# A two-layer decoder: spreads padded to 128x128, identity products between steps, and the loop over groups written out

**Trace summary.** The page is one execution under the profiler, slowest core; times in us unless marked ns, Lnnn a source line. Parts: engine busy times, 40 slices in busy tenths (PEclk is TensorE's granted clock), DMA queues, the critical chain, the costliest instruction groups (busy, mean ns, idle before and its releaser), DMA issues. The chain is left out here.

```text
span 2394.8 us, 48783 instructions
## 1 busy us (share of the span) xinstructions
PE 2016.1 (84%) x18208; PEld 1301.9 (54%) x18208; DVE 1353.1 (57%) x3215; ACT 981.3 (41%) x1719; POOL 453.6 (19%) x659
## 2 busy tenths in 40 slices
PE   6788789987899778997789978998789987899594
PEld 3456456654566445664456645566455654566352
DVE  3434745656456564667546575465745656456555
ACT  3333445334453344524544335443354434444161
POOL 4102221023110321104211132112221023110021
PEclk7579755986559775698557875588755887559755
DMA  5000000000000000000000000000000000000000
GB/s 176 1 1 1 1 2 2 1 13 1 2 2 1 13 1 2 2 13 1 2 1 2 13 1 2 2 2 13 2 2 2 1 13 1 2 2 1 5 2 5
DMA packets 14698, 18.58 MB, mean 8 GB/s; under 512 B 1000, under 2 KB 11656, under 8 KB 14056
## 3 DMA queue, kind: packets, MB, share of 16 engines
q1 hardware_dynamic: 14440, 15.13, 2.1%
HBM read 13.03 MB, written 2.10 MB: 6 GB/s over the span
## 5 line engine op out<-in xcount | busy, mean ns | idle before, releaser
L783 ACT ACTIVATE hit<-ps,keys 96x512 bf16<-96x512 f32 x536 | 361.8, 683 | 209.1 <-PE ps L450 177.9
L450 PEld LDWEIGHTS ps<-tab,hit 96*128 96x128 bf16 x7680 | 332.4, 111 | 161.4 <-issue 157.8
L450 PE MATMUL ps<-uT,pick 96*96 96x512 f16 x640 | 395.7, 621 | 17.4 <-ACT hit L783 11.9
L450 PE MATMUL ps<-tab,hit 96*128 96x32 bf16 x7680 | 328.9, 191 | 0.0
L697 ACT COPY PT<-ps 128x512 f32<-128x512 f32 (+1 forms) x256 | 149.2, 583 | 418.5 <-PE ps L497 417.2
L497 PE MATMUL ps<-early,Pq 128*77 128x128 f32 (+1 forms) x1024 | 259.5, 401 | 62.0 <-ACT PT L697 42.9
L450 PE MATMUL ps<-KM,qT 32*128 32x308 f32 (+1 forms) x512 | 180.9, 795 | 151.1 <-DVE Pq L984 71.9
L1185 DVE TENSOR_TENSOR scratch<-ps,w 128x320 f32<-128x320 f32 x256 | 124.9, 490 | 321.0 <-PE ps L450 320.9
L901 POOL TENSOR_TENSOR scratch<-scratch 128x160 f32<-128x160 f32 x256 | 142.7, 559 | 762.0 <-DVE scratch L1185 762.0
L497 PEld LDWEIGHTS ps<-early,Pq 128*77 128x77 f32 (+1 forms) x1024 | 172.8, 211 | 193.1 <-issue 102.2
L450 PE MATMUL ps<-xT,w_fc 128*128 128x512 f32 x512 | 246.0, 619 | 21.2 <-ACT hT L755 21.2
(11 more groups left out here) (164 smaller groups left out, 2502.9 us busy)
## 6 DMA issues: line engine op xcount, KB each, us to landing
xin<-in_x_dram SPq DMA_DIRECT2D x8, 256.0 KB, 4.1
w_fc<-in_L_ffn_fc_w_dram SPq DMA_DIRECT2D x1, 2048.0 KB, 22.6
out_dram<-xs SPq DMA_DIRECT2D x16, 128.0 KB, 2.3
late<-in_late_dram SPq DMA_DIRECT2D x1, 1453.0 KB, 11.6
ctxin<-in_ctx_dram SPq DMA_DIRECT2D x8, 154.0 KB
hT<-in_mask_BxS_if_dram SPq DMA_DIRECT2D x1, 1232.0 KB, 13.2
bias<-in_c_bias_dram SPq DMA_DIRECT2D x1, 1024.0 KB, 8.5
pick<-in_c_pick_dram SPq DMA_DIRECT2D x1, 720.0 KB, 18.0
```

The lines of the kernel that those rows point to most:

```text
L450: return pe.matmul(o, lhsT, rhs, start=start, stop=stop, skip_group_check=shared)
L783: act.activation(hit[:, j % NHIT, :], ap(("hit", j))[0:NKP, :], ACT.Relu, bias=hitbias[:, :]).then_inc(em(("hit", j)), 1)
```

**Starting point.**

| | us |
|---|---|
| median of 3 runs | 2389.74 (2384.09 to 2393.06) |
| the profiled execution, its own time | 2396.67 |
| its span in the trace | 2394.8 |
| TensorE busy | 2016.1 (84%) |
| VectorE busy | 1353.1 (57%) |
| ScalarE busy | 981.3 (41%) |
| GpSimd busy | 453.6 (19%) |
| mean granted TensorE clock | 0.704 |

**Reference program.**

```python
x = ln(x + attn_alibi(x))            # 16 heads of 8, causal, softmax
x = ln(x + cross_attn(x, ctx))       # 77 keys, softmax
x = ln(x + moe_gelu_top2(x))         # 8 experts, 128 -> 512 -> 128
x = ln(x + linear_attn(x))           # elu + 1
x = ln(x + sampled_attn(ctx, x))     # 5 sampled places for each head and token:
    # i0 = floor(ix); dx = ix - i0
    # sk = 0.5 * ((1 - dx) * K[i0] + dx * K[i0 + 1]), sv likewise from V
    # softmax over the 5 samples of q . sk, times sv
x = ln(x + spiking_ffn(x))           # relu squared, 5 steps
```

**Modification.** The two arrays of the spread, `pick` and `uT`, get 128 rows and `pick` 128 columns, zero where they are new; the spread writes 128 rows of its bank, of which 96 are read as before. `keep_busy` multiplies the identity with itself: after each chunk of attention but the last of a sequence, into the unused third quarter of the PV bank (one product, three in the first attention from step 12 on), and ahead of the wait for two layer norms (four and six products), into the bank that the transposition then overwrites. The loop becomes straight code.

```diff
--- before.py
+++ after.py
@@ -33,6 +33,9 @@
 EPS = 1e-5
 VN = 3
 VECTOR_ROW = range(2, H - 1)
+BUSY = (1, 1)
+BUSY_LATE = 3
+BUSY_NORM = {1: 4, 2: 6}
 START = (0, 0)
 CHAIN = (55, 77)
 
@@ -227,9 +230,8 @@
                         second(gy, step)
 
             both(START, None)
-            if G > 1:
-                with eng.Fori(0, G - 1, 1) as i:
-                    both((i, 1), (i, 0))
+            for n in range(1, G):
+                both((0, n), (0, n - 1))
             both(None, (0, G - 1))
 
 
@@ -267,7 +269,7 @@
         w3_proj = sb("w3_proj", [P, NE, NF, D])
         w5_off = sb("w5_off", [D, P])
         bias1 = sb("bias1", [P, H, P])
-        pick = sb("pick", [NKP, HHS, NKP], F16)
+        pick = sb("pick", [P, HHS, P], F16)
         qscale1 = sb("qscale1", [P, 1])
         qbias1 = sb("qbias1", [P, 1])
         zero = sb("zero", [P, D])
@@ -325,7 +327,7 @@
         tab = sb("tab", [NKP, B, 3, H, 4 * E], BF16)
         q5 = sb("q5", [P, H, B, E])
         w01 = sb("w01", [P, B, HS, 2])
-        uT = sb("uT", [NKP, 2, T], F16)
+        uT = sb("uT", [P, 2, T], F16)
         NHIT = 2 * NS
         hit = sb("hit", [NKP, NHIT, T], BF16)
         o5 = sb("o5", [P, B, D])
@@ -448,6 +450,11 @@
         def _(pe):
             def mm(o, lhsT, rhs, start=True, stop=True, shared=False):
                 return pe.matmul(o, lhsT, rhs, start=start, stop=stop, skip_group_check=shared)
+
+            def keep_busy(o, n, start):
+
+                for _ in range(n):
+                    mm(o, ident[:, :], ident[:, :], start=start, shared=not start)
 
             def transpose_x(g, s, src):
                 pe.wait_ge(em(("xT", s)), bank_free(g, ("xT", s)))
@@ -512,6 +519,8 @@
                                    start=(t == 0 and c == 0), stop=(c == NCH - 1), shared=True)
                     if c == NCH - 1:
                         m.then_inc(wr(name), 1)
+                    else:
+                        keep_busy(ap(name)[:, 2 * P:3 * P], BUSY[s - 1] if s == 2 or i < 12 else BUSY_LATE, False)
 
             def first(g, step):
                 if step == ("a1", 0) and g is START:
@@ -535,6 +544,8 @@
                     project(g, "k2T", w2_k[:, :], cT[:, :, 1:1 + NKEY])
                     project_rows(g, "v2", w2_v[:, :], lambda b: cT[:, b, 1:1 + NKP], D, NKP)
                 elif step == "xT1":
+                    pe.wait_ge(em(("xT", 1)), bank_free(g, ("xT", 1)))
+                    keep_busy(ap(("xT", 1))[:, 0:P], BUSY_NORM[1], True)
                     pe.wait_ge(ln_ready.sem, ln_ready.at(g, 1))
                     transpose_x(g, 1, xs)
                 elif step == "prep2":
@@ -542,6 +553,8 @@
                     project(g, "q2T", w2_q[:, :], xT[:, :])
                     pe.wait_ge(em("q2T"), product_read(g, "q2T"))
                 elif step == "xT2":
+                    pe.wait_ge(em(("xT", 2)), bank_free(g, ("xT", 2)))
+                    keep_busy(ap(("xT", 2))[:, 0:P], BUSY_NORM[2], True)
                     pe.wait_ge(ln_ready.sem, ln_ready.at(g, 2))
                     transpose_x(g, 2, xs)
                 elif step == "gates":
@@ -578,7 +591,7 @@
             def spread(g, j):
 
                 pe.wait_ge(em(("hit", j)), bank_free(g, ("hit", j)))
-                mm(ap(("hit", j))[0:NKP, :], pick[:, j % HHS, :], uT[:, j // HHS, :]).then_inc(wr(("hit", j)), 1)
+                mm(ap(("hit", j)), pick[:, j % HHS, :], uT[:, j // HHS, :]).then_inc(wr(("hit", j)), 1)
 
             def gather(g, h, p, n):
 
@@ -1309,10 +1322,10 @@
     rel = q[None, :] - q[:, None]
     bias = np.where(rel[:, None, :] <= 0, slopes[None, :, None] * rel[:, None, :], np.float32(-1e30))
     key = np.arange(NKP) - 1 - NCTR
-    pick = np.zeros((NKP, HHS, NKP), np.float16)
+    pick = np.zeros((P, HHS, P), np.float16)
     for j in range(HHS):
-        pick[j, j, :] = 2 * key
-        pick[HHS + j, j, :] = -1
+        pick[j, j, 0:NKP] = 2 * key
+        pick[HHS + j, j, 0:NKP] = -1
     head = np.arange(D) // E
     block = (head[:, None] == head[None, :]).astype(np.float32)
     return {
```

**Outcome.** The kernel now needs 3.9% less time.

The changed kernel takes 2289.47 us in the median of four runs (2286.62 to 2313.52), the kernel before beside it 2389.35 us: 0.961 of the time, 95% interval 0.954 to 0.967. The range held, but it ended 64 us above the point predicted.

A forecast was written before the change was run, and what follows sets the result against it. The prediction took TensorE to bound most of the kernel, busy 84% of the span, at half clock in the heads. Its sum: 2390 - 190 (clock lift) + 45 (products) - 20 (loop) = 2225 us, range 2090 to 2410 us.

The forecast's parts named there:

- the shapes: In the sampling heads: 96x96 spreads, 32-column gathers and 32-row scores, not idling, looked like what holds the clock at 0.50.
- The size of the lift: Saving from a higher TensorE clock in the heads' stretch: 225 us over eight groups if full, about 190 if in part.
- a full lift: Heads' stretch: TensorE's 106 us would halve at full clock, but 85 us expected; 28 us less per group, 225 over eight.
- a lift in part: Clock lifted only partly, as the stretch at 0.67 before: about 190 us saved, the first attention's share included.
- The 113 us of a group of 276 us: Length taken for the heads' stretch in each group; TensorE's work there was 0.94 x 113 = 106 us.
- ScalarE and VectorE bind: Heads' stretch at full clock: ScalarE, 0.68 us per hit row, and VectorE limit it, with waits between; 85 us expected.
- The same duration at a given clock: Sampling heads: a 128x128 spread keeps the same 512 columns, so lasts as long as a 96x96 one at equal clock.
- The products: 368 identity products, 46 per group, 0.23 us each at full clock: 85 us, half hidden in waits, 45 us lost.
- The loop: Without the loop, TensorE's restart, 13.8 us over six turns, and some register work go: 20 us gained.
- The feared case: Heads stay at 0.50, products cost 0.46 us each, 100 us on the path: 2460 us; slower had chance 0.19.

**Why the prediction was right in direction and 64 us too low.**

The main cause is the clock of TensorE, lifted by the padding of the spreads, the products of `pick` with `uT` in the sampling heads. With the loop written out and nothing else the kernel took 2372.75 us, with the padding as well 2252.31 us: 120 us for the padding. Its clock in the stretch where the second attention and the sampling heads run together rose from 0.53 to 0.76 in the mean of seven bodies, on the way from the lower of its two levels, 1.2 GHz, to 2.4 GHz, and the mean length of the stretch fell from 129.9 to 115.0 us. Padding the rows alone, which leaves the step of a spread at the lower clock as long as before, gave 0.77, 115.6 us and a kernel of 2273.0 us.

- **What held the clock.** The prediction said that idling did not, since TensorE was busy 19.10 of 20 us at 0.50 in the heads alone, and named the shapes. That was right. After the change it is busy 19.20 of 20 us there at 0.93. The Trainium skill, "TensorE: Matmul & The Clock Gate", section "What's actually happening", has the gate go by how busy TensorE has been recently. By the engine's busy time alone this trace does not agree: 19.10 us of 20 got 0.50, and identity products on a 32x32 corner of the array, with the same 128 columns moved, lifted the kernel's mean clock no higher (0.807 against 0.81 without them), while whole-array ones gave 0.837.
- **The size of the lift: the step that failed.** The prediction put a full lift at 28 us a group, 225 us over eight, and counted 190 us for a lift in part. Padding measured 120 us; these 70 us are the miss, less 8 us that the products cost less than counted. The lift came to half of the way to 1.00: the mean clock of the stretch with the heads went from 0.53 to 0.76, and it is 15 us shorter, 104 us over seven bodies, with 10 us more in the heads alone at the end. So half of the way gave about half of the 225 us, where the prediction counted five sixths. In the first attention, whose share it included, the padding gave 1.4 us a body, less than the bodies differ among themselves. The clock falls back between the heads: in 6 us mostly of scores, transpositions and narrow products it was 0.50 with TensorE busy 5.77 us, in 6 us mostly of heads 1.00 with 5.67 us. The 113 us of a group of 276 us that the sum starts from are off too: the stretch is 129 us in the mean and the body 288.

  That a faster clock does not give back half of TensorE's time was allowed for, as the prediction had ScalarE and VectorE bind and waits between. The traces show two reasons. A spread with its twelve gathers, the narrow products that follow it, does not halve: it took 0.80 us at 0.50 before, and at 1.00 in the changed kernel 0.53 us in the quick step below and 0.59 in the median, as the gathers take 0.37 us at 0.50 and here still 0.30 at 1.00 (start, length):

```profile
2186.63 0.39 PE L452 MATMUL ps<-uT,pick 128*128 128x512 f16 x1
2186.86 0.46 PE L452 MATMUL ps<-tab,hit 96*128 96x32 bf16 x12
2187.16 0.38 PE L452 MATMUL ps<-uT,pick 128*128 128x512 f16 x1
```

  And waits take a part: in one body with padding and straight code alone TensorE's busy time in the stretch was 94.22 us against 116.99 before, 23 us less, and the stretch 115.2 against 131.0 us, 16 us less. TensorE's wait for the shifted scores of the second attention went from 9.4 to 12.7 us there. The heads alone at the end fell from 68.6 to 58.7 us from first to last spread. In 20 us of them ScalarE is busy 16.65 us, but TensorE 19.20, so ScalarE is near its limit there and not shown to bind.
- **The same duration at a given clock: wrong.** The prediction said that a spread of 128x128 takes as long as one of 96x96. At 0.50 the step of a spread and its gathers fell from 0.80 to 0.75 us, and a load of weights from 0.16 to 0.10 us. It is the columns: with 128 rows and 96 columns the step stayed at 0.80 us, with 96 rows and 128 columns it was 0.75. The Trainium skill, "TensorE: Matmul & The Clock Gate", section "Weight-path perf modes — Fast Weight Load (FWL) and DoubleRow", says that the fast load is on for 128 weights in a type other than float32; this trace agrees for its f16 spreads (102 ns with 96 rows and 128 columns, 134 ns with 128 rows and 96 columns, means over both clocks).
- **The products.** The prediction counted 45 us lost after hiding half. They cost 37 us by the medians: 2252.31 us without, 2289.47 with. The reason given was incomplete. On a 32x32 corner they cost 74 us; on the whole array about half of that comes back, with a clock of 0.83 instead of 0.77 in the first attention. The prediction also let them share in the lift of the heads, and there they gave almost nothing: 0.77 without them, 0.78 with, and a stretch 4 us longer. Without the padding they made the kernel 55 us slower.
- **The loop.** The prediction had 20 us. Written out alone it gave 19 us (2391.83 to 2372.75), mainly TensorE's restart after each turn, 13.8 us in the trace before.
- **The feared case.** The prediction's way to slower had the clock at 0.50 and 100 us of products on the path, 2460 us; its own terms give 2470. Products and straight code without the padding come near to it: 0.56 in the stretch and 2427.75 us, with the products at 55 us.

The three steps, 19 and 120 us gained and 37 lost, are read along one chain of kernels, so that they add up to the whole by construction. In another order they differ, as the 55 us of the products without the padding show. Which of the products cost most, those in the attention steps or those ahead of the layer norms, was not tried.

**What to carry to other kernels.**

Read the granted clock beside the busy time, by stretch: here TensorE, busy 95% of a stretch at the lower clock, could still be sped up, and zeros in unused rows of a product that had to run anyway did it at no cost in columns moved. Products made only to lift the clock have to earn their own time; here they earned half of it. Before counting a halved TensorE as saved time, look whether its products halve at all (here a spread with its gathers went from 0.80 to 0.59 us) and which engine feeds it: here 23 us less TensorE gave 16 us.

**What was not expected of the hardware.**

- Rows and columns of a product did not weigh alike for the clock. The same spreads with 128 rows and 96 columns raised the mean clock of the stretch with the second attention and the heads from 0.53 to 0.77, with 96 rows and 128 columns to 0.62, and with both padded it was 0.76.
- Rows that hold only zeros suffice for that: the padded rows of both operands are zero, and the clock rose all the same.
- Weights of 128 columns loaded faster than weights of 96, 100 against 154 ns in the mean, 0.10 against 0.16 us at the lower clock, in f16.
- Twelve gathers of 32 columns gained little from the clock: 0.37 us at 0.50, and at 1.00 still 0.30 in a quick step.
